# Attention: casts and transposed low copies moved from DVE to ACT

### What is the reference?

```python
x = x + tanh(g_xattn[0]) * xattn0(layernorm(x), ctx)   # 16 heads of 16, 77 keys
x = x + tanh(g_ffn[0])   * ternary_ffn(layernorm(x))
x = x + tanh(g_xattn[1]) * xattn1(layernorm(x), ctx)
x = x + tanh(g_ffn[1])   * experts(layernorm(x))
# xattn: softmax((xn Wq)(ctx Wk)^T / 4) (ctx Wv), then Wo and a bias
```

### What was edited?

The casts of the normed rows and of the context to 16 bits, and the copies of the transposed low parts of x and of the context, are done by ACT instead of DVE. On ACT the low copy of x follows the high one behind slot 0, the context cast stands behind slot 1, and behind slot 7 stand the low copy of the context and then the cast of rows for the half after next. Where DVE had the cast of the context, it had it at the end of a half.

```diff
--- before.py
+++ after.py
@@ -65,8 +65,8 @@
 
 SLOTS = {
     "pe": {"xh": 0, "xl": 0, "q0": 1, "q1": 1, "max": (5, 6, 7, 8, 9, 10, 11, 12), "mt": 16, "ch": 10, "cl": 11, "p0": 14, "p1": 16},
-    "act": {"x": 0, "q0": 2, "q1": 2, "c": 7, "mt": 9},
-    "dve": {"x": 1, "q0": 3, "q1": 3, "max": (3, 3, 3, 4, 4, 5, 6, 7), "stats": 1, "attend": 4, "c": 6, "out": 9, "norm": 6},
+    "act": {"x": 0, "ctx": 1, "q0": 2, "q1": 2, "c": 7, "xs": 7, "mt": 9},
+    "dve": {"q0": 3, "q1": 3, "max": (3, 3, 3, 4, 4, 5, 6, 7), "stats": 1, "attend": 4, "out": 9, "norm": 6},
     "pool": {"c": 4, "rsqrt": 4, "bias": 5, "x": 7, "lo": (0, 1, 2, 3, 5, 7, 9)},
 }
 
@@ -785,7 +785,7 @@
                                      KT[:, 0, g, b0 * NK:].rearrange("p (b k) -> p b k", k=NK), maskk[:, h:h + 1])
                 last.then_inc(sem("kb_ready"), 1)
 
-            def half(l, i, par, front, back):
+            def half(l, i, par, front, back, ahead):
                 gi = i + NG * l
                 qp = 1 - par
 
@@ -804,11 +804,17 @@
                     exp(n)
                     if front and n == at["x"]:
                         x_hi(gi + 1)
+                        x_lo(gi + 1)
+                    if back and n == at["ctx"]:
+                        ctx_hi(gi - 1)
                     for m in range(KC):
                         if front and n == at[f"q{m}"]:
                             q_hi(gi + 1, qp, m)
                     if back and n == at["c"]:
                         c_hi(gi - 1)
+                        c_lo(gi - 1)
+                    if ahead and n == at["xs"]:
+                        rows_hi(gi + 2)
                     if front and n == at["mt"]:
                         m_t(gi + 1, qp)
 
@@ -828,24 +834,46 @@
                 act.wait_ge(sem("cT_ps"), 2 * gi + 1)
                 A.copy(cT[:, 0, :, :], ps[:, WT, :].bitcast(F16).rearrange("p (c n) -> p c n", c=KC)).then_inc(sem("cThi_ready"), 1)
 
+            def rows_hi(gi):
+                act.wait_ge(sem("xn_ready"), gi + 1)
+                A.copy(xs[0], xn.rearrange("p t d -> p (t d)")).then_inc(sem("xhi_ready"), 1)
+
+            def x_lo(gi):
+                act.wait_ge(sem("xT_ps"), 2 * gi + 2)
+                A.copy(xT[:, 1, :, :], ps[:, WF + 1, :].bitcast(F16).rearrange("p (c n) -> p c n", c=KC)).then_inc(sem("xTlo_ready"), 1)
+
+            def ctx_hi(gi):
+                act.wait_ge(sem("pv_free"), 4 * gi + 4 + 2)
+                A.copy(cs[0], cx.rearrange("p t d -> p (t d)")).then_inc(sem("chi_ready"), 1)
+
+            def c_lo(gi):
+                act.wait_ge(sem("cT_ps"), 2 * gi + 2)
+                A.copy(cT[:, 1, :, :], ps[:, WT + 1, :].bitcast(F16).rearrange("p (c n) -> p c n", c=KC)).then_inc(sem("cTlo_ready"), 1)
+
             def batch(l, b, first=False, last=False):
-                half(l, 2 * b, 0, True, not first)
-                half(l, 2 * b + 1, 1, not last, True)
+                half(l, 2 * b, 0, True, not first, not last)
+                half(l, 2 * b + 1, 1, not last, True, not last)
 
             def attention(l):
+                g0 = NG * l
+                rows_hi(g0)
                 prep(l)
                 act.wait_ge(sem("bq_ready"), l + 1)
-                g0 = NG * l
                 x_hi(g0)
+                x_lo(g0)
                 q_hi(g0, 0, 0)
                 q_hi(g0, 0, 1)
                 late_keys()
                 m_t(g0, 0)
+                rows_hi(g0 + 1)
                 batch(l, 0, first=True)
                 with act.Fori(1, B - 1) as b:
                     batch(l, act.snap(b))
                 batch(l, B - 1, last=True)
+                ctx_hi(NG * (l + 1) - 1)
                 c_hi(NG * (l + 1) - 1)
+                c_lo(NG * (l + 1) - 1)
+
             def ffn():
                 def xq_copy(b, v):
                     act.wait_ge(sem("xqT_ps"), 2 * b + v + 1)
@@ -1001,7 +1029,6 @@
                     dve.wait_ge(sem("whi_ready"), 2 * l + n + 1)
                     V_.scalar_tensor_tensor(dst[:, 1, :, :], wraw[:, w, :, :], WS, dst[:, 0, :, :],
                                             ALU.mult, ALU.subtract).then_inc(sem("wsplit"), 1)
-                x_lo(NG * l)
                 for b in range(B // 2):
                     for g in range(KC):
                         last = V_.tensor_tensor(KB[:, b, 0, g, :].rearrange("p (h k) -> p h k", k=NK),
@@ -1037,12 +1064,7 @@
                 for t in range(GT):
                     xt = X[:, t + GT * i, :] if isinstance(i, int) else X[:, bass.ds(i * GT + t, 1), :]
                     ins = V_.tensor_scalar(xn[:, t, :], xt, mv[:, t, 0:1], rstd[:, t:t + 1], ALU.subtract, ALU.mult)
-                link(ins)
-                V_.tensor_copy(xs[0], xn.rearrange("p t d -> p (t d)")).then_inc(sem("xhi_ready"), 1)
-
-            def x_lo(gi):
-                dve.wait_ge(sem("xT_ps"), 2 * gi + 2)
-                V_.tensor_copy(xT[:, 1, :, :], ps[:, WF + 1, :].bitcast(F16).rearrange("p (c n) -> p c n", c=KC)).then_inc(sem("xTlo_ready"), 1)
+                ins.then_inc(sem("xn_ready"), 1)
 
             def q_lo(gi, par, m):
                 dve.wait_ge(sem("qhi_ready"), KC * gi + m + 1)
@@ -1071,14 +1093,6 @@
                         ins = V_.tensor_tensor(dst[:, t], pv[u][:, t, :, 0:HD],
                                                rec[:, u, t, :].unsqueeze(2).to_broadcast([P, HG, HD]), ALU.mult)
                     ins.then_inc(sem("pv_free"), 1)
-
-            def ctx_hi(gi):
-                dve.wait_ge(sem("pv_free"), 4 * gi + 4 + 2)
-                V_.tensor_copy(cs[0], cx.rearrange("p t d -> p (t d)")).then_inc(sem("chi_ready"), 1)
-
-            def ctx_lo(gi):
-                dve.wait_ge(sem("cT_ps"), 2 * gi + 2)
-                V_.tensor_copy(cT[:, 1, :, :], ps[:, WT + 1, :].bitcast(F16).rearrange("p (c n) -> p c n", c=KC)).then_inc(sem("cTlo_ready"), 1)
 
             def add_out(l, gi, i, u):
                 dve.wait_ge(sem("o_ps"), 2 * gi + u + 1)
@@ -1168,8 +1182,6 @@
                 for n in range(NSLOT):
                     if n not in SLOTS["pool"]["lo"]:
                         p_lo(gi, par, n)
-                    if front and n == at["x"]:
-                        x_lo(gi + 1)
                     for m in range(KC):
                         if front and n == at[f"q{m}"]:
                             q_lo(gi + 1, 1 - par, m)
@@ -1182,8 +1194,6 @@
                         if back:
                             dve.wait_ge(sem("clo_ready"), gi)
                         attend(gi, 0)
-                    if back and n == at["c"]:
-                        ctx_lo(gi - 1)
                     if back and n == at["out"]:
                         add_out(l, gi - 1, i - 1, 0)
                         add_out(l, gi - 1, i - 1, 1)
@@ -1194,7 +1204,6 @@
                     for job in (extra or {}).get((par, n), ()):
                         job()
                 attend(gi, 1)
-                ctx_hi(gi)
 
             def batch(l, b, first=False, last=False):
                 extra = ternary() if first and l == 0 else {}
@@ -1221,10 +1230,9 @@
                 if l == 0:
                     dve.wait_ge(sem("x_in2"), 48)
                 batch(l, 0, first=True)
-                loop(1, B - 1, 8, lambda b: batch(l, b))
+                loop(1, B - 1, 6, lambda b: batch(l, b))
                 batch(l, B - 1, last=True)
                 gi = NG * (l + 1) - 1
-                ctx_lo(gi)
                 add_out(l, gi, NG - 1, 0)
                 add_out(l, gi, NG - 1, 1)
                 if l:
```

### What does the profiler show before the change?

How to read it: one execution, slowest core, us unless ns; L and a number is a source line. 1 busy time by engine, 2 the same in 40 slices (tenths; PEclk the granted TensorE clock), 3 DMA queues, 4 the chain that set the end, 5 groups by cost and what they waited for, 6 DMA issues and landing times.

```text
span 1297.1 us, 29724 instructions
## 1 busy us (share of the span) xinstructions
PE 1018.9 (79%) x9299; PEld 739.2 (57%) x9300; DVE 941.3 (73%) x2061; ACT 581.6 (45%) x995; POOL 641.3 (49%) x500
## 2 busy tenths in 40 slices
PE   6668899765655665898998432489999999999996
PEld 3335555442333442455555322368888888888886
DVE  4788887849888869688886598746666666666664
ACT  1435555427876983465556165022222333333321
POOL 4246566733654544566566455024455444445444
PEclk6789999977766887999999755589999999999998
DMA  8000000022111100000000186212222323323231
GB/s 264 1 1 2 2 1 0 1 69 84 39 44 49 49 1 1 1 2 2 1 0 2 41 262 215 57 34 48 45 41 45 49 44 47 47 41 49 43 48 17
DMA packets 49295, 57.99 MB, mean 45 GB/s; under 512 B 10643, under 2 KB 43797, under 8 KB 49109
## 3 DMA queue, kind: packets, MB, share of 16 engines
q0 software_dynamic: 15168, 19.50, 9.3%
q1 hardware_dynamic: 28692, 29.35, 7.2%
q10 hardware_dynamic: 5376, 8.39, 1.8%
HBM read 40.30 MB, written 18.74 MB: 46 GB/s over the span
## 4 chain that ended last, share of the span: by engine, by line
PE 52%; DVE 28%; issue 7%; ACT 6%; POOL 4%; DMA 2%; DVEq 1%; SPq 0%; POOLq 0%; ACTq 0%
PE ps L721 16%; PE ps L735 16%; DVE WE L1056 4%; DVE area L1103 4%; PE ps L438 2%; PE ps L506 2%; PE ps L489 2%; PE ps L492 1%; PE ps L491 1%; PE ps L490 1%; DVE WE L1039 1%; PE ps L709 1%; ACT WE L858 1%; PE ps L472 1%; DVE area L1320 1%
## 5 line engine op out<-in xcount | busy, mean ns | idle before, releaser
L946 ACT ACTIVATE X<-ps,b1t 128x256 f32<-128x256 f32 x312 | 131.0, 471 | 330.5 <-PE ps L721 330.5
L1673 POOL DMA_INDIRECT out<-area x78 | 129.9, 1665 | 204.7 <-DMA out<-area 111.3
L721 PE MATMUL ps<-area,WE 128*128 128x256 f16 x1872 | 216.5, 276 | 5.7 <-DVE area L1432 3.4
L735 PE MATMUL ps<-WE,X 128*128 x1872 | 210.6, 273 | 0.0
L721 PEld LDWEIGHTS ps<-area,WE 128*128 x1872 | 183.6, 99 | 35.4 <-issue 11.1
L1579 POOL TENSOR_TENSOR area<-WE,area 128x512 f16<-128x512 f32 (+1 forms) x112 | 139.1, 1249 | 114.3 <-ACT WE L801 114.2
L735 PEld LDWEIGHTS ps<-WE,X 128*128 128x128 f16 x1872 | 181.6, 98 | 20.3
L798 ACT ACTIVATE area<-ps 128x512 f16<-128x512 f32 (+1 forms) x160 | 95.9, 599 | 139.4 <-PE ps L492 137.3
L1056 DVE TENSOR_REDUCE WE<-ps 128x8 bf16<-128x616 f32 x128 | 101.1, 795 | 39.5 <-PE ps L438 38.9
L1665 POOL DMA_INDIRECT area<-rows,area x82 | 83.8, 1022 | 65.1 <-DVE area L1468 30.3
L1451 DVE TENSOR_TENSOR X<-X 128x512 f16<-128x512 f32 x156 | 108.4, 695 | 5.4
(11 more groups left out here) (220 smaller groups left out, 1973.7 us busy)
## 6 DMA issues: line engine op xcount, KB each, us to landing
area<-ew SPq DMA_DIRECT2D x16, 512.0 KB, 3.8
area<-ew ACTq DMA_DIRECT2D x16, 512.0 KB, 5.4
rows<-area SPq DMA_DIRECT2D x8, 512.0 KB, 3.1
out<-X SPq DMA_DIRECT2D x8, 512.0 KB, 6.0
X<-x SPq DMA_DIRECT2D x3, 1024.0 KB, 11.5
area<-fw SPq DMA_DIRECT2D x2, 1024.0 KB, 11.3
area<-rows,area POOLq DMA_INDIRECT x82, 2.8
out<-area POOLq DMA_INDIRECT x78, 3.8
```

Of the source, the lines that this page charges most:

```text
L721: last = T.matmul(ps[:, H1 + q, (m % 2) * ST:(m % 2 + 1) * ST], lw, xsT[:, par, w, c, :], start=n == 0, stop=n == 5)
L735: last = T.matmul(ps[:, YB2[s_], 0:D], hid[:, par, w, m * ST + s_ * P:m * ST + (s_ + 1) * P], rw, start=n == 0, stop=n == 3 * MC - 1)
L946: last = A.activation(gel[:, q, v * ST:(v + 1) * ST], ps[:, 1 + q, v * ST:(v + 1) * ST], ACT.Gelu, bias=b1t[:, bass.ds(e * MC + 2 * q + v, ...
L1673: G.indirect_dma_start(out, bass.IndirectOffsetOnAxis(ap=scatter_now[:, par, s_:s_ + 1], axis=0), yb[:, par, s_, :], None, bounds_check=B ...
```

### How long did it take before?

| what | value |
|---|---|
| time, median of 3 runs | 1297.64 us (1297.45 to 1297.73) |
| the profiled execution: its time, its span | 1299.17 us, 1297.1 us |
| busy share of the span: PE, DVE, ACT, POOL | 79%, 73%, 45%, 49% |
| busy from 90 to 190 us (layer 0): PE, DVE, ACT, POOL | 87.89, 83.48, 55.05, 63.56 us |
| granted clock of PE from 90 to 190 us | 1.00 |
| same copy of x (ACT, line 817) in two halves that follow | starts at 117.41 and 143.62 us |
| exponentials of slots 1 and 2 (line 798) | start at 144.53 and 145.50 us |

### Did it help?

Run time went up by 0.59%.

The changed kernel takes 1305.83 us (1303.80 to 1306.68, four executions), the kernel before 1297.55 us on the same chip: a ratio of 1.0059 with a 95% interval of 1.0043 to 1.0075, so 0.6% slower. The traced execution of the change took 1303.80 us (span 1301.6 us), the traced one of before 1299.17 us (span 1297.1 us): the pair of traces holds 4.5 us of the 8.3 us between the medians, since the one execution is the fastest of the changed kernel's four and the other lies 1.6 us above its kernel's median.

A forecast was written before the change was run, and what follows sets the result against it. No engine is full; a loop of waits through ACT, DVE and PE sets the attention halves' pace. 1297.6 + 10 (some 11 steady halves) - 5 (four halves of layer 0) gives about 1303 us, range 1288 to 1317.

The forecast's parts named there:

- The front: Front of an attention half: low copy of x and context cast delay query copies about 1.9 us; about 0.9 us stays.
- The copy of the context's low part: Back of a half: this copy, gone from DVE ahead of norm, returns 0.67 us.
- The cast of rows on ACT: Back of a half: DVE's last subtraction starts about 2.05 us after norm, where it was 1.35; +0.7 us.
- The sum of a half: Each steady attention half: 0.9 - 0.67 + 0.7, about +0.9 us.
- Eleven steady halves: Attention layers: some 11 steady halves, each about +0.9 us, give +10 us.
- -5 us where DVE carries the FFN's preparation: Four halves at layer 0's start and end, DVE the chain: lifting work off gives back about 1.3 us each.
- The other side: If PE's own waits hide ACT's delay: -1.36 us in 15 halves, about 1277 us; chance of faster 0.30.

### Why was the prediction right, and where a step of it failed?

The main cause: the kernel became slower because ACT, which runs in order, got a copy and a cast ahead of the query copies that a loop through ACT, DVE and PE waits for. Each of the nine steady halves, the repeated middle of the two attention layers, went from 26.12 to 27.04 us. With only these two jobs put back on DVE the half took 25.89 us; with nothing but the context cast moved behind the query copies on ACT it took 26.08 us, and the kernel 1293.18 us instead of 1305.83. Taking 56 us of work off DVE helped the steady halves little, since DVE waited there before: it now waits longer for the query copies (26.3 us from 90 to 250 us, where it was 6.1). The same move helped where DVE was in the chain: the first two halves of layer 0 and the preparation ahead of them became 4.1 us shorter. The busy share did not tell the two places apart, as DVE was busy 25.29 of 30 us from 60 to 90 us, where the move helped, and 83.48 of 100 us from 90 to 190 us, where it hurt. The Trainium skill's page "Perfetto Trace Analysis", section "Optimizing Scalar/DVE Operations", says that moving work from DVE to ACT may make sense where DVE is saturated; here the trace agrees only if saturated is read as being in the chain, and not as a busy share of 83 or 84%.

The prediction forecast 1303 us; 1305.83 was measured. Its steps:

- **The front, +0.9 us a half, as the two jobs ahead of the query copies delay the maxima.** The mechanism was right, as the query copies start 1.85 us later (forecast 1.9), but the size was 0.2 us too small: the maxima start 1.11 us later. The prediction took all of the 0.7 us between the end of the second low part and the maxima as slack; in the changed kernel 0.28 us of it remain, the way from that end to the matmul. Put right, 1.5 us of delay less 0.4 us of slack gives the 1.1.
- **The copy of the context's low part, gone from DVE ahead of the norm of rows, -0.67 us.** Right: norm starts 0.60 us sooner behind the last maximum ahead of it. The run with both front jobs put back on DVE, at 25.89 us, fits it: 26.12 - 0.60 + 0.36 = 25.88.
- **The cast of rows on ACT, +0.7 us, because the pair of exponentials behind it (that of slot 8, the ninth of a half's ten; the prediction counted it as the eighth) holds DVE's last subtraction. This step failed.** The subtraction does start 0.74 us later, but that is not what sets its end: before and after it ended 0.55 us after POOL's own subtraction, because the two collide. Only the cast's greater length on ACT counts, +0.36 us. With only the cast put back on DVE the half fell by 0.36 us and not by 0.74; with the exponentials put ahead of the cast the subtraction took 0.68 us instead of 1.84.
- **The sum of a half, +0.9 us.** It measured +0.92. That this agrees is luck, since two terms that were wrong offset each other: 1.16 at the last maximum ahead of norm where 0.9 was put, 0.36 for the cast where 0.7 was put, and -0.60.
- **Eleven steady halves, +10 us.** There are nine, +8.1 us in the traces.
- **-5 us where DVE carries the FFN's preparation.** The first two halves of layer 0 and the preparation ahead of them gave 4.1 us, more than the two halves' share of 2.6; the last batch gave nothing and lost 0.9 us (from the layer's last copy of x to the last exponential 46.95 us for 46.01). The preparation of layer 1 gave another 1.3 us, which was not forecast.
- **The other side, 1277 us if PE's waits hid ACT's delay.** They did not: DVE's wait for ACT grew from 6.1 to 26.3 us.

In the traced pair the losses of the halves (8.1 us), the gains at the layers' starts (4.1 and 1.3 us) and a loss of 1.8 us between the layers, half of it in the last batch, come to +4.5 us; that this is close to the +5 us of the forecast is in part luck too. The medians differ by 8.3 us. The other executions of the changed kernel were 1.2 to 2.9 us slower than the traced one and have no trace, so where that lies stays open.

Two of the runs did not follow their steady halves. With only the low copy of x back on DVE the halves took 26.11 us and the kernel 1305.92 us: its trace shows 8.3 us more at the starts of the layers, in part the copy itself in DVE's chain and PE at its lower clock level, and 3.4 us between the layers. With only the cast of rows back on DVE the halves took 26.68 us and the kernel 1309.25 us, with 4.0 us more between the layers. In both, 2.8 us of the time between the layers come from one small copy of DVE at the start of the FFN that began just behind a sum of POOL and took 4.35 or 4.36 us instead of 0.16. Why it came behind POOL there, and the rest of the 8.3 us, stay open.

### What carries over to other kernels?

Before a job is moved to an idle engine, look at what stands behind its new place in that engine's order: here a cast of 0.94 us, put ahead of copies that a loop waits for and behind another job already there, cost 0.96 us a half, and put behind these copies it gave all of that back. Slack hides the first such job and not the second: with only one of the two jobs ahead of the copies, all but about 0.2 us of it was hidden. Busy time tells nothing of this; the idle time of the next engine in the loop, and who ends it, does. A row that is longer in one place than in another is to be suspected of waiting: move it away from what it overlaps before its length is put into a sum.

### What did the runs show of the hardware that was not expected?

A subtraction on DVE of two operands in SBUF took 0.68 us where POOL was idle (in the run with the cast of rows behind the ninth pair of exponentials), and 1.84 or 2.23 us where POOL's subtraction of 128x1024 had begun 0.84 or 0.45 us ahead of it; in both cases it ended 0.55 us after POOL's end. DVE's cast of the context shows the same: 1.25 us beside a subtraction of POOL, ending 0.55 us after it (POOL 142.22 to 143.38 us, the cast to 143.93), where the cast of rows, of the same shape, took 0.69. A copy of only 128x8 at the start of the FFN took 0.16 us ahead of POOL's sum and 4.35 us behind its start, ending 0.03 us after it. It goes the other way too: POOL's next subtraction, begun 0.59 us ahead of the end of DVE's, took 1.61 us, and 1.16 us in the run just named, where DVE's was already done. These lengths fit an engine that stands still until the other is done, and not one that is slowed; the profile shows such a wait as a longer instruction and not as idle time.

The Trainium skill's page "SBUF — State Buffer", section "Who interferes with whom", says that a DVE instruction with two SBUF inputs contends with an instruction of GpSimd (POOL) that reads SBUF, and that whoever comes second is blocked until the first is done: by that rule the subtraction needs its full length after POOL's end, and the trace agrees to within 0.13 us, as 0.55 us of it came after that end, for 0.68 us alone. It does not hold beside every instruction of POOL: within a POOL operation of 128x4 that took 1.04 us (from 153.23 us of the kernel before) the subtraction, begun at 153.57 us, took 0.68 us as if alone.
